# Adaptive FFN kernel: z one tile further ahead, one power for three columns, the floor on ScalarE, down weights in halves, the last tile by halves

### Which function is being tuned?

```python
# x (128, 32, 256), cond (128, 128); v = x, q = cond
q_emb = relu(q @ W3 + b3)
h = relu(((n * v + sum(v, axis=1)) * q_emb[:, None, :]) @ W2 + b2)     # n = 32
xq = quant(h)                                                       # per row: s = 127 / max(max|h|, 1e-5)
x1, x3 = split(xq @ w13.T)                                          # 704 columns each
gated = square(relu(x1)) * x3
inner = gated * rsqrt(mean(gated * gated) + 1e-5) * norm_w
out = x + quant(inner) @ w2.T
```

### What does the change do?

- z is made five tiles ahead instead of four, in four buffers instead of two. In the first steps POOL makes it at the end of the step; later it starts only after VectorE has rounded the previous tile.
- `pow` works on three columns instead of two; the third gives the reciprocal of the hidden maximum of tile s+3. The reciprocal and its scaling leave VectorE for all but the first three tiles, and ScalarE's rounding of the hidden tile now waits for POOL.
- The floor of the peak is made by ScalarE, after its sum of squares, instead of by VectorE.
- The down weights are loaded, rounded and split in two halves, the first before step 0, all by the end of step 1.
- The last tile is gated, squared, rounded and turned by halves; before that, the residual of step 30 is moved behind the peak.
- Two more warm-up matmuls stand in the opening, and the query product goes to two banks.

```diff
-SCALE_AHEAD = 4
+SCALE_AHEAD = 5
-WARM_UP = (6, 3, 2)
+WARM_UP = (6, 4, 3)
...
+        def scale_of(t):
+            return rec1[:, t.index:t.index + 1] if t.before(COND_AHEAD) else steps[:, (t.j + 1) % 2, 1:2]
+        def scale_known(engine, t):
+            if t.before(COND_AHEAD):
+                engine.wait_ge(rec1_ready, t.index + 1)
+            else:
+                done(engine, steps_ready, t.ahead(-COND_AHEAD))
...
@@ sync
+            load_down(0)
             load_in(Tile(0, 4))
             sp.dma_start(normw_rows[:], norm_w.partition_broadcast(P)).then_inc(normw_loaded, 16)
             load_in(Tile(0, 5))
-            sp.dma_start(w2_raw[:], w2).then_inc(w2_loaded, 16)
+            load_down(1)
@@ gpsimd, scale_x
+                if not t.before(SCALE_AHEAD + DOWN_BEHIND):
+                    done(pool, gq_ready, t.ahead(-SCALE_AHEAD - 1))
@@ gpsimd, step
-                if s.ahead(SCALE_AHEAD).live:
+                if s.ahead(SCALE_AHEAD).live and not s.before(DOWN_BEHIND):
                     scale_x(s.ahead(SCALE_AHEAD))
...
-                    pool.tensor_tensor(powers[:, t.j, :], squares[:, t.j, :], minus_half[:], ALU.pow).then_inc(powers_ready, 1)
+                    pool.tensor_tensor(powers[:, t.j, :], squares[:, t.q, 0:3], exponents[:], ALU.pow).then_inc(powers_ready, 1)
-                    pool.tensor_tensor(step2[:, t.j:t.j + 1], squares[:, t.j, 0:1], powers[:, t.j, 0:1], ALU.mult).then_inc(step2_ready, 1)
+                    pool.tensor_tensor(steps[:, t.j, :], squares[:, t.q, bass.ds(0, 2, 3)], powers[:, t.j, bass.ds(0, 2, 2)], ALU.mult).then_inc(steps_ready, 1)
...
+                if s.before(DOWN_BEHIND):
+                    scale_x(s.ahead(SCALE_AHEAD))
@@ tensor
+            def turn_last_halves(t):
+                done(pe, iqT_ready, t.ahead(-1))
+                pe.wait_ge(gq_half_ready, 1)
+                pairs = gq[:, t.j, :].bitcast(F16)
+                for k in range(TURNS - 1):
+                    last = pe.transpose(turn_g[:, k * P:(k + 1) * P], pairs[:, k * P:(k + 1) * P], ident[:])
+                last.then_inc(turn_g_half_ready, 1)
+                done(pe, xqT_ready, t)
+                done(pe, gq_ready, t)
+                pe.transpose(turn_last, pairs[:, (TURNS - 1) * P:TURNS * P], ident[:]).then_inc(turn_g_ready, 1)
@@ scalar
-                done(act, rec1_ready, t)
+                scale_known(act, t)
                 done(act, turn_h_ready, t.ahead(-2))
-                act.activation(hq[:, t.j, :], hb[:, t.j, :], ACT.Relu, scale=rec1[:, t.j:t.j + 1]).then_inc(hq_ready, 1)
+                act.activation(hq[:, t.j, :], hb[:, t.j, :], ACT.Relu, scale=scale_of(t)).then_inc(hq_ready, 1)
...
+                    done(act, ss_ready, t)
+                    lowest = (QUANT_FLOOR / QMAX) ** 2
+                    act.activation(floor[:, t.j:t.j + 1], ss[:, t.j:t.j + 1], ACT.Copy, scale=lowest, bias=lowest * NORM_EPS).then_inc(floor_ready, 1)
...
-                if s.before(2):
-                    round_down(2 * s.index, (2, CHUNKS)[s.index])
+                if s.first_is(0):
+                    round_down(1)
...
+            round_down(0)
             run(act, step)
@@ vector, live_step
+                if is_last(s):
+                    gate_half(s, 0)
+                    gate_round(s.ahead(-1))
+                    gate_half(s, 1)
+                    peak_by_halves(s)
+                    residual(s.ahead(-DOWN_BEHIND))
+                    return
...
                 if s.first_is(0):
+                    split_down(0, CHUNKS // 2)
                     hidden(s.ahead(COND_AHEAD - 1))
-                if s.first_is(DOWN_BEHIND):
-                    split_down_rest()
...
                     bias_max(t)
-                    hidden_scale(t)
-                gate_floor(s)
-                done(dve, floor_ready, s)
-                if s.ahead(-DOWN_BEHIND).live and not s.first_is(TILES - 1):
+                peak_waits(s)
+                if s.ahead(-DOWN_BEHIND).live and not s.first_is(TILES - 2):
                     residual(s.ahead(-DOWN_BEHIND))
                 gate_peak(s)
...
                 if s.first_is(1):
-                    split_down(0, 2)
-                if s.first_is(2):
-                    split_down(2, WHOLE)
+                    split_down(CHUNKS // 2, WHOLE)
+                    split_down_rest()
```

More of the change, by code:

```diff
@@ L137, in adaln_ffn_kernel @@
         per_inv1 = sb("per_inv1", [P, 2])
-        rec1 = sb("rec1", [P, 2])
-        inv1 = sb("inv1", [P, UNROLL])
+        rec1 = sb("rec1", [P, COND_AHEAD])
         ss = sb("ss", [P, 2])
         floor = sb("floor", [P, 2])
-        squares = sb("squares", [P, 2, 2])
-        powers = sb("powers", [P, 2, 2])
-        step2 = sb("step2", [P, 2])
+        ss_halves = sb("ss_halves", [P, 2])
+        peak_halves = sb("peak_halves", [P, 2])
+        squares = sb("squares", [P, UNROLL, 4])
+        powers = sb("powers", [P, 2, 3])
+        steps = sb("steps", [P, 2, 2])
         inv2 = sb("inv2", [P, UNROLL])
@@ L163, in adaln_ffn_kernel @@
         w13_loaded = [[sem(f"w13_loaded{part}_{bank}") for bank in range(2)] for part in range(PARTS)]
-        w2_loaded = sem("w2_loaded")
+        w2_loaded = [sem(f"w2_loaded{half}") for half in range(2)]
         zeros_ready = sem("zeros_ready")
@@ L211, in adaln_ffn_kernel @@
         y_ready = sem("y_ready")
+        x1_half_ready = sem("x1_half_ready")
+        x3_half_ready = sem("x3_half_ready")
+        r_half_ready = sem("r_half_ready")
+        rr_half_ready = sem("rr_half_ready")
+        g_half_ready = sem("g_half_ready")
+        ss_half_ready = sem("ss_half_ready")
+        peak_half_ready = sem("peak_half_ready")
+        peak_joined = sem("peak_joined")
+        ss_joined = sem("ss_joined")
+        gq_half_ready = sem("gq_half_ready")
+        turn_g_half_ready = sem("turn_g_half_ready")
+        iqT_half_ready = sem("iqT_half_ready")
         LAST = TILES - 1 + DOWN_BEHIND
@@ L257, in product_bank, with inv1_of, is_last @@
             return ps_x1[:, 0, :] if t.first_is(TILES - 3) else ps_h[:, :] if t.first_is(TILES - 2) else ps_out[:, :]
+        def inv1_of(t):
+            return squares[:, (t.q - COND_AHEAD) % UNROLL, 2:3]
+        def scale_of(t):
[5 more added lines that the diff above has]
+                done(engine, steps_ready, t.ahead(-COND_AHEAD))
+        def is_last(t):
+            return t.first_is(TILES - 1)
         def slot(t):
@@ L325, in _ @@
             pool.memset(ident[:], 0.0).then_inc(pool_const, 1)
-            for column, number in ((minus_half, -0.5), (eps_col, NORM_EPS)):
-                pool.memset(column[:], number).then_inc(pool_const, 1)
-            pool.wait_ge(pool_const, 3)
+            for columns, number in ((exponents[:, 0:2], -0.5), (exponents[:, 2:3], -1.0), (eps_col[:], NORM_EPS), (squares[:, :, 3:4], QMAX)):
+                pool.memset(columns, number).then_inc(pool_const, 1)
+            pool.wait_ge(pool_const, 5)
             pool.affine_select(out=ident[:], in_=ident[:], compare_op=ALU.not_equal, fill=1.0, base=0,
@@ L366, in step @@
                     done(pool, ss_ready, t)
-                    pool.tensor_tensor(squares[:, t.j, 1:2], ss[:, t.j:t.j + 1], eps_col[:], ALU.add).then_inc(var_ready, 1)
+                    if is_last(t):
+                        pool.wait_ge(ss_half_ready, 1)
+                        pool.tensor_tensor(ss[:, t.j:t.j + 1], ss_halves[:, 0:1], ss_halves[:, 1:2], ALU.add).then_inc(ss_joined, 1)
+                        pool.wait_ge(ss_joined, 1)
+                    pool.tensor_tensor(squares[:, t.q, 1:2], ss[:, t.j:t.j + 1], eps_col[:], ALU.add).then_inc(var_ready, 1)
                 t = s
@@ L394, in _ @@
             for k in range(KD):
-                last = pe.matmul(ps_out[:, k * B:(k + 1) * B], w3_sb[:, k * P:(k + 1) * P], cond_sb, start=True, stop=True)
-            last.then_inc(qemb_ps_ready, 1)
+                pe.matmul((ps_out, ps_h)[k][:, 0:B], w3_sb[:, k * P:(k + 1) * P], cond_sb, start=True, stop=True).then_inc(qemb_ps_ready, 1)
             pe.wait_ge(ones_ready, 1)
@@ L408, in condition @@
                 for k in range(KD):
-                    last = pe.matmul(ps_h[:, 0:D], zT[:, t.j, k, :, :].rearrange("p b n -> p (b n)"), w2c_sb[:, k, :],
+                    last = pe.matmul(ps_h[:, 0:D], zT[:, t.q, k, :, :].rearrange("p b n -> p (b n)"), w2c_sb[:, k, :],
                                      start=(k == 0), stop=(k == KD - 1))
@@ L443, in down @@
                     pe.wait_ge(qemb_ready, 1)
-                done(pe, iqT_ready, t)
+                if is_last(t):
+                    pe.wait_ge(iqT_half_ready, 1)
+                else:
+                    done(pe, iqT_ready, t)
                 if t.ahead(3).live:
@@ L453, in down @@
                 for n, (k, w) in enumerate(parts):
+                    if is_last(t) and (k, w) == (WHOLE - 1, w2_hi):
+                        done(pe, iqT_ready, t)
```

(64 more changed lines are left out.)

64 lines of the change are left out of this document (34 added, 30 removed).

### Where does the old version spend its time?

One profiled execution on the slowest core, in us unless ns is written; L12 is line 12 of the kernel. 1 busy time (PEld: TensorE's weight loads), 2 busy tenths in 40 slices (PEclk: granted clock), 3 DMA queues, 4 the chain that ended last, 5 costly groups with the idle time before them and its releaser, 6 DMA issues.

```text
span 187.3 us, 4207 instructions
## 1 busy us (share of the span) xinstructions
PE 176.7 (94%) x1137; PEld 159.6 (85%) x1137; DVE 164.3 (88%) x429; ACT 131.9 (70%) x232; POOL 100.6 (54%) x231
## 2 busy tenths in 40 slices
PE   7999993999999999999999999999999999999873
PEld 3478983999999988999989988999989999999762
DVE  2688999769999899999999899999999999998881
ACT  2467976277887687786777687786777778887930
POOL 1585956545555456665555456665555555634230
PEclk9999999699999999999999999999999999999999
DMA  5991221113222122222222122222222111123202
GB/s 158 346 326 45 56 58 32 32 55 88 84 83 66 48 72 67 84 84 84 84 82 69 45 72 67 84 84 84 84 84 83 58 45 42 56 65 114 80 28 88
DMA packets 14845, 15.77 MB, mean 84 GB/s; under 512 B 1649, under 2 KB 13810, under 8 KB 14834
## 3 DMA queue, kind: packets, MB, share of 16 engines
q1 hardware_dynamic: 14834, 15.64, 27.2%
HBM read 11.44 MB, written 4.19 MB: 83 GB/s over the span
## 4 chain that ended last, share of the span: by engine, by line
PE 47%; DVE 26%; issue 11%; ACT 6%; POOL 4%; DMA 2%; DVEq 1%; SPq 1%; POOLq 0%
PE ps_x L427 22%; PE ps_out L454 13%; PE ps_h L409 9%; DVE g L567 6%; DVE gg L581 4%; DVE gq L625 4%; DVE gq L621 3%; DMA w_raw<-w 2%; DVE hb L593 2%; DVE w_lo L646 2%; DVE total L611 2%; ACT r L527 2%; ACT rr L530 2%; PE ps_turn_g L436 2%; DVE y L637 1%
## 5 line engine op out<-in xcount | busy, mean ns | idle before, releaser
L427 PE MATMUL ps_x<-w_hi,xqT 128*128 128x352 f32 x256 | 84.5, 332 | 0.0
L427 PE MATMUL ps_x<-w_lo,xqT 128*128 128x352 f32 x256 | 83.0, 326 | 0.0
L373 POOL TENSOR_TENSOR powers<-squares,minus_half 128x2 f32<-128x2 f32 x32 | 23.3, 729 | 56.6 <-DVE squares L581 56.5
L454 PE MATMUL ps_out<-w_hi,iqT 128*128 128x256 f32 x180 | 47.0, 297 | 3.1 <-issue 2.2
L427 PEld LDWEIGHTS ps_x<-w_hi,xqT 128*128 128x128 f32 x256 | 49.1, 192 | 0.8 <-ACT xqT L514 0.5
L427 PEld LDWEIGHTS ps_x<-w_lo,xqT 128*128 128x128 f32 x256 | 49.1, 192 | 0.1
L545 ACT ACTIVATE gg<-g 128x704 f32<-128x704 f32 x32 | 25.4, 793 | 17.6 <-DVE g L567 17.4
L454 PE MATMUL ps_out<-w_lo,iqT 128*128 128x256 f32 x150 | 37.4, 284 | 0.0
L454 PEld LDWEIGHTS ps_out<-w_hi,iqT 128*128 128x128 f32 x180 | 34.3, 191 | 3.6 <-issue 2.3
L409 PE MATMUL ps_h<-w2c_sb,zT 128*128 128x256 f32 x128 | 35.8, 403 | 1.2 <-POOL zT L348 0.8
L621 DVE SCALAR_TENSOR_TENSOR gq<-g,powers,normw_rows 128x512 int8<-128x512 f32 x64 | 33.7, 565 | 0.9 <-POOL powers L373 0.5
(11 more groups left out here) (57 smaller groups left out, 190.4 us busy)
## 6 DMA issues: line engine op xcount, KB each, us to landing
x_res<-x SPq DMA_DIRECT2D x32, 128.0 KB, 2.1
out<-y SPq DMA_DIRECT2D x32, 128.0 KB, 1.7
xT<-x_turned SPq DMA_DIRECT2D x31, 128.0 KB, 2.1
w_raw<-w SPq DMA_DIRECT2D x4, 352.0 KB, 5.4
w_raw<-w SPq DMA_DIRECT2D x1, 768.0 KB, 6.5
normw_rows<-norm_w SPq DMA_DIRECT2D x1, 352.0 KB, 5.7
head_sb<-head SPq DMA_DIRECT2D x1, 321.0 KB, 3.1
w2c_sb<-w_cond SPq DMA_DIRECT2D x1, 256.0 KB, 3.0
```

The costliest lines, as they stand in the source:

```text
L373: pool.tensor_tensor(powers[:, t.j, :], squares[:, t.j, :], minus_half[:], ALU.pow).then_inc(powers_ready, 1)
L427: last = pe.matmul(ps[:, bank, 0:HB], xqT[:, t.j, k, :], w[:, part, bank, k, :], start=(n == 0), stop=(n == len(parts) - 1))
L454: last = pe.matmul(ps[:, 0:D], iqT[:, t.j, k, :], w[:, k, :], start=(n == 0), stop=(n == len(parts) - 1))
```

### How fast was the old version?

| what | before |
|---|---|
| time, median of 3 runs | 189.09 us |
| profiled execution: time / span | 189.15 us / 187.3 us |
| busy: PE, DVE, ACT, POOL | 94%, 88%, 70%, 54% |
| PE busy in 20-30, 30-40, 40-50, 180-188 us | 9.22, 7.83, 10.00, 3.42 us |
| PE clock granted in 30-40 us, in 40-50 us | 0.83, 1.00 |
| DVE busy in 20-30, 30-40, 50-60 us | 9.66, 7.76, 9.61 us |
| reciprocal (L599), scale (L601), floor (L577) on DVE, one each, middle | 0.17, 0.15, 0.14 us |
| gate (L567), peak (L581) on DVE, mean | 0.95, 0.94 us |

### What was predicted before the run?

The prediction took TensorE to bound the kernel, through opening waits, a fallen clock and the middle tiles. 189.1 less 2.4 (opening), 1.2 (middle) and 0.7 (tail) gave 184.8 us, range 182.0 to 187.8 us.

### Did it help?

The kernel now needs 4.2% less time.

The changed kernel takes 181.31 us (median of 4 runs, 180.85 to 181.55) against 189.17 us (4 runs of the kernel before, beside it). The ratio is 0.9576, 95% interval 0.9529 to 0.9623: 4.2% faster. It lies just under the range that was forecast, 182.0 to 187.8 us. The profiled execution took 181.55 us with a span of 179.7 us, against 189.15 and 187.3.

A forecast was written before the change was run, and what follows sets the result against it.

The forecast's parts named there:

- the earlier split: Opening: down weights split two steps earlier, so the 2.17 us wait of TensorE's first down product goes.
- The low clock behind the wait: Opening, between first and second down product: most of the 0.95 us lost at the lower clock goes.
- 0.9 us of splitting in step 0: Opening: about 0.9 us of splitting enters step 0, part returning as a later gate; 2.4 us gained in the opening.
- The middle can gain 4 us at most: Middle 24 tiles: 5.18 us each against 5.01 without TensorE waits, so at most 24 times 0.17, some 4 us.
- a loop through VectorE, POOL and ScalarE: Middle: rounding waits for the power, making a loop of 5.1 to 5.2 us a tile; only 1.2 us gained.
- z a tile ahead: Middle: making z a tile earlier takes POOL out of TensorE's path; no separate size given.
- The end gains 1.0 us by the halves: Tail: earlier down products gain about 1.0 us, third column and extra joins give back 0.3; 0.7 us gained.
- The way to a slower kernel: Middle: third column costs 0.25 us, rounding waits, loop 5.4 us a tile, 5.3 us lost, 191.3 us; slower by over 0.5%: 0.09.

### Why was the prediction right or wrong?

The main cause of the outcome: in the middle the kernel before was paced by VectorE at 5.18 us a tile, while TensorE needs 5.007, and the change took VectorE below TensorE. It did so in two ways, each enough by itself: reciprocal, scale and floor (the small instructions) left VectorE, and POOL's wait, by which z is begun only after VectorE's last rounding, took that rounding from 713 to 344-347 ns. The share of 60 to 140 us in which VectorE is busy, times the period of each kernel, gives its busy time per tile:

| kernel | VectorE busy in 80 us | us per tile busy | period |
|---|---|---|---|
| before, with its overlap and its small instructions | 74.95 | 4.85 | 5.18 |
| changed, both measures undone, z still five ahead | 74.75 | 4.90 | 5.245 |
| changed, only POOL's wait undone | 76.16 | 4.77 | 5.008 |
| changed, only the small instructions back | 73.95 | 4.63 | 5.010 |
| before, with only the small instructions taken off | 70.78 | 4.43 | 5.007 |
| changed | 68.47 | 4.29 | 5.007 |

Up to 4.77 us of VectorE a tile the period is TensorE's; at 4.85 and above it is VectorE's, which has some 0.33 us of gaps a tile besides. Nearly all of these gaps stand before the residual, for the floor, and around reciprocal and scale (4.1, 0.7 and 0.7 us over 20 tiles before), so they leave with the small instructions; with these back they come to 0.29 us, 4.92 with the busy time, still under 5.007. The waits say the same: the gate waited 0.0 us in the kernel before, 13.6 us in 21 tiles in the changed one. Either measure alone is enough: with the small instructions back the kernel took 182.28 us, with POOL's wait out 182.14 us, with both undone 187.48 us. The whole of the middle's 4.12 us can be had by taking the small instructions off alone: this edit by itself on the kernel before gave the same 120.16 us for 24 tiles, and 184.82 us in all.

The prediction's steps, one by one:

- *In the opening, TensorE waits 2.17 us for the last piece of the down weights, and the earlier split takes that wait away.* Right. With the weights put back alone the kernel took 184.18 us, and the wait stood again, 1.69 us long. The weights are worth 1.36 us of the 3.35 that the opening gained.
- *The low clock behind the wait, 0.95 us, mostly goes.* It went, and it was larger. From first to second down product the kernel before took 39.06 - 32.34 = 6.72 us and the changed one 35.71 - 30.70 = 5.01, so 1.71 us, since the first down product itself ran slow as well. Whether the wait caused the fall stays open: the wait came without a fall behind it in two traces, with the weights put back and in the kernel before with only the small instructions taken off, whose second down product came at 38.23 us; but there it was 1.69 us long, not 2.17. So part of the 1.71 us may be the luck of the pair of executions that was profiled. The Trainium skill, "TensorE: Matmul & The Clock Gate", section "Part 1: The HAM clock gate (the "warmup" mystery)", says that an idle stretch puts the array at 1.2 GHz and that the number of slow matmuls at a kernel's start varies from run to run with the same kernel. On the first, idling of 1.69 us was followed by no low clock in these two traces, and 2.61 us ahead of the first turn was followed by one. The traces agree on the second: kernels with this same opening had a mean clock of 1.000 in some runs and 0.991 in others.
- *0.9 us of splitting in step 0 comes back as a later gate, so the opening is worth 2.4 us.* Mis-sized: it measured 3.35. The gates of the first four tiles started at 15.40, 20.44, 26.13 and 30.60 us, before at 15.46, 20.45, 25.45 and 30.84. One gate came 0.68 us later, and the next was already early again. 1.71 for the clock and 1.36 for the weights leave 0.28 for all the rest, the two added warm-up matmuls among it; the terms are from different pairs of traces, and no run undid the warm-up alone, so this split is rough.
- *The middle can gain 4 us at most, but a loop through VectorE, POOL and ScalarE of 5.1 to 5.2 us a tile leaves only 1.2.* This is the step that failed, and it carried the miss. The bound was right (24 times 0.17; 4.12 measured). The loop was not: in the changed kernel the gates at 85.88, 90.79 and 95.69 us are 4.91 and 4.90 apart, below TensorE's 5.007. The waits that were forecast are there (ScalarE's rounding stands 0.78 us for POOL), but the path was another. The forecast has the power start when the peak ends, as it does in the kernel before. In the changed kernel the peak is over at 89.94 us and the power starts only at 90.64, behind POOL's own z addition (89.20 to 90.41); POOL had begun z only when VectorE's last rounding was over (88.02). POOL's waits for the peak over the middle, before (59 to 163 us) and after (56 to 156 us; total, times, longest):

```profile
POOL powers L373 <- DVE squares L581: 36.9, 20, 2.0
```

```profile
POOL powers L421 <- DVE squares L681: 1.5, 1, 1.5
```

Adding durations also overshoots: the next instruction starts before the last one's duration has run out, and on ScalarE from the start of the sum of squares at 87.33 to the end of the second square at 90.69 (89.90 + 0.79) it is 3.36 us, where the durations of that stretch add up to 3.59. The prediction gives no terms for its loop, so how much of the excess comes from which is open. It also passed over what POOL's wait for the rounding does to VectorE, which by itself would have been enough: with the small instructions put back and the wait kept, the last rounding took 344 ns for 713, the peak 948 for 942, and 24 tiles 120.24 us.
- *z a tile ahead takes POOL out of TensorE's path.* It does (12 waits for z, 3.4 us in all, in the middle of the kernel before, none in the changed one), but it gave nothing in the middle: with z five ahead and VectorE unrelieved the period was 5.245 us, and TensorE stood 13 times, 3.4 us in all, at the same product behind VectorE's read instead; with z four ahead and VectorE relieved the period was 5.007. TensorE's wait for z was a result of VectorE's pace, not a cause.
- *The end gains 1.0 us by the halves and gives 0.3 back.* The parts had the right sign. The halves gave 0.82 us (from the 26th down product to the last it took 20.53 us with the last tile whole, 19.71 in the changed kernel). Three-column power and floor on ScalarE gave back 0.63 (19.71 against 19.08 us with these back on VectorE), twice the forecast: while TensorE no longer paces, the tiles follow one another by ScalarE's chain, whose gates lie 164.78 - 160.32 = 4.46 us apart, before 176.26 - 172.03 = 4.23, and the power takes 0.86 us for 0.70. Against the kernel with these back on VectorE, two gates lose 0.22 and 0.24 us and the power 0.16, together 0.62. Net 0.13 us, where 0.7 was forecast.
- *The way to a slower kernel was a third column at 0.25 us, with rounding waiting for it.* The column costs 0.16 us (860 against 701 ns). At 0.25 the loop of 4.91 would have come to 5.00 at most (an estimate: 0.09 more), still under TensorE's 5.007.

In sum: 2.4 + 1.2 + 0.7 = 4.3 us were forecast, 3.35 + 4.12 + 0.13 = 7.60 were measured in the span. The direction and the places of opening and middle were right; the middle was mis-sized by 2.9 us, the opening by 0.95, and the end by 0.57 the other way. The measured time has some luck in it: all four runs of the changed kernel were without the low stretch in the opening, where four kernels with its opening had it in 10 of 24 runs. At that rate the changed kernel would take some 0.6 us more, 181.9 us (an estimate: 10/24 of 1.4 us), which changes nothing in the account of the middle.

POOL's work on z and VectorE's rounding and peak hold each other up when they overlap: the last rounding takes 713 ns for 347, the peak 1083 for 942. The overlap is named in the Trainium skill too: "GPSIMD Engine Reference", section "1. Specifications", has the interfaces of GpSimd to SBUF (the on-chip memory) shared with VectorE, with contention for VectorE instructions with two SBUF inputs. The traces agree: rounding and peak have two such inputs. The token sum has one, and took 406 ns also where POOL's z addition ran beside it (sum from 90.16 us, addition from 90.19 to 90.80, in the kernel before with only the small instructions taken off).

### What carries over to other kernels?

Where two engines lie within a few per cent of each other, compute each one's busy time a tile, with the gaps that belong to its instructions, and ask first whether a change takes the slower one below the other; beyond that point more relief brings nothing, and two measures that each suffice look worthless when either is undone alone. A chain across engines is to be summed by start-to-start distances from the trace, not by durations, and it has to be followed anew after the change: a new wait can move it to another path. And work that is moved off the pacing engine is paid back at the end of the kernel, where the chain through the engines that took it over sets the time.

### What did the runs show of the hardware?

- POOL's z operations and VectorE's rounding and peak slow each other: the z addition took 617 ns in the kernel before and 1040 ns in the changed one, where it falls on VectorE's peak. Which is hit depends on the order. In two rows of the middle the one that started first kept its time: in the changed kernel the peak from 89.00 us took 0.94 us and the addition from 89.20 took 1.21; without POOL's wait the addition from 90.44 took 0.62 and the peak from 90.58 took 1.22, and POOL's next addition, of 128x1, took 0.84 us from 91.02 for 0.19 elsewhere. With the wait and the small instructions on VectorE neither was hit on average: rounding 344 ns, peak 948, z operations 617 and 616.
- The power on POOL took 701 ns for two columns and 860 ns for three, of 128 partitions each.
- TensorE's mean granted clock differs between runs of one kernel. The 24 runs of the kernel before beside the experiments all had 0.972 to 0.995; the changed kernel had 0.996 to 1.000 in all 4, but four kernels with its opening had 0.996 or more in only 14 of 24. In the trace of the kernel with the last tile whole, which has the low stretch, the four warm-up matmuls ahead of the first turn took 1.03 us, TensorE then stood idle for 2.61 us, and the granted clock was 0.66 from 10 to 15 us, a mean of its two levels of 1.2 and 2.4 GHz; in the changed kernel's trace the same four took 1.91 us, the idle time was 0.82 us, and the clock stayed at 1.00 from 10 us on. The figure 1.00 is also given for 5 to 10 us in both traces, though by the durations the changed kernel's TensorE was slow there: the four products of the first h took 2.08 us from 5.94, against 1.10 from 5.87 in the other, so a mean clock of 1.000 does not say that the opening ran at full speed. The second down product came 1.34 us later in the former (37.05 against 35.71). Faster warm-up matmuls left a longer gap; that the gap is what lets the clock fall was not tried.
